# A graph layer's gather stage: groups of eight blocks per tile, and at most one of four and one of two

### Which function is being tuned?

```python
h = layernorm(x)
out = h @ root + bias
for r in range(8):
    mask = (edge_type == r)
    sums = segment_sum(h[src] * mask[:, None], dst, num_segments=1250)
    cnt = segment_sum(mask, dst, num_segments=1250)
    out = out + (sums / maximum(cnt, 1)[:, None]) @ weight[r]
z = concatenate([out, h], axis=1) @ w_gate + b_gate
x = x + tanh(out) * z + h * (1 - z)
# then a mixture of experts: 8 experts, top 2, hidden 512, with layer norms
```

### What was edited?

A tile's blocks are counted in pairs. As many groups of eight as fit are taken, then one group of four if the count asks for it, then one group of two. The program handles 34 groups of eight, ten of four and ten of two: 332 blocks in 54 groups. A group of eight is worked as two halves of four into the same banks of PSUM and is flushed once. There are still 44 passes: 34 with one group of eight, five with two groups of four, and five with two groups of two (passes 8, 19, 30, 41 and the last). The sort finds for each edge, group and tile which kind it belongs to. Core of the diff:

```diff
@@ -23,8 +23,12 @@
 EC = -(-EDGES // EP)
 PAD_DST = P * 4096
 GROUP = 4
-GROUPS = (EDGES + TILES * (GROUP * P - 1)) // (GROUP * P)
-BLOCKS = GROUPS * GROUP
+LONG, SHORT = 2 * GROUP, GROUP // 2
+SIDE_GROUPS = 2 * TILES
+LONG_GROUPS = -(-((EDGES + TILES * (SHORT * P - 1)) // (SHORT * P) - 3 * TILES) // 4)
+GROUPS = LONG_GROUPS + SIDE_GROUPS
+BLOCKS = LONG_GROUPS * LONG + TILES * GROUP + TILES * SHORT
+QUADS = 2 * LONG_GROUPS + SIDE_GROUPS
 BLOCK_T = P
 BLOCKS_T = (2 * N + E * (BLOCK_T - 1)) // BLOCK_T
 TILES_T = BLOCKS_T
@@ -49,7 +53,7 @@
...
-PASSES = BLOCKS // SLOTS
+PASSES = QUADS // 2
...
@@ -719,26 +730,86 @@
...
-                    link(v.tensor_scalar(t_count, t_count, float(GROUP * P - 1), None, ALU.add))
+                    link(v.tensor_scalar(t_count, t_count, float(SHORT * P - 1), None, ALU.add))
                     link(v.tensor_copy(t_int, t_count))
-                    link(v.tensor_scalar(t_int, t_int, (GROUP * P).bit_length() - 1, None, ALU.logical_shift_right))
-                    link(v.tensor_copy(t_groups, t_int))
+                    link(v.tensor_scalar(t_int, t_int, (SHORT * P).bit_length() - 1, None, ALU.logical_shift_right))
+                    link(v.tensor_scalar(t_bit, t_int, 1, None, ALU.bitwise_and))
+                    link(v.tensor_copy(t_odd, t_bit))
+                    link(v.tensor_scalar(t_int, t_int, 1, None, ALU.logical_shift_right))
+                    link(v.tensor_scalar(t_bit, t_int, 1, None, ALU.bitwise_and))
+                    link(v.tensor_copy(t_mid, t_bit))
+                    link(v.tensor_scalar(t_int, t_int, 1, None, ALU.logical_shift_right))
+                    v.tensor_copy(t_groups, t_int)
+                    v.memset(t_mid_start, 0.0)
+                    v.memset(t_odd_start, 0.0)
                     link(v.memset(t_start, 0.0))
                     for t in range(1, TILES):
+                        v.tensor_tensor(t_mid_start[:, t:t + 1], t_mid_start[:, t - 1:t], t_mid[:, t - 1:t], ALU.add)
+                        v.tensor_tensor(t_odd_start[:, t:t + 1], t_odd_start[:, t - 1:t], t_odd[:, t - 1:t], ALU.add)
                         link(v.tensor_tensor(t_start[:, t:t + 1], t_start[:, t - 1:t], t_groups[:, t - 1:t], ALU.add))
 
-                    link(v.scalar_tensor_tensor(out=t_off, in0=t_start, scalar=float(GROUP * P), in1=t_off,
+                    v.tensor_tensor(mid_used, t_mid_start[:, TILES - 1:TILES], t_mid[:, TILES - 1:TILES], ALU.add)
+                    link(v.tensor_tensor(long_used, t_start[:, TILES - 1:TILES], t_groups[:, TILES - 1:TILES], ALU.add))
...
+                def owners():
...
+                    v.memset(mid_tile, 0.0)
+                    v.memset(odd_tile, 0.0)
                     link(v.memset(l_tile, 0.0))
                     for t in range(1, TILES):
+                        v.scalar_tensor_tensor(out=mid_tile, in0=side_mid, scalar=t_mid_start[:, t:t + 1], in1=mid_tile,
+                                               op0=ALU.is_ge, op1=ALU.add)
+                        v.scalar_tensor_tensor(out=odd_tile, in0=side_odd, scalar=t_odd_start[:, t:t + 1], in1=odd_tile,
+                                               op0=ALU.is_ge, op1=ALU.add)
                         link(v.scalar_tensor_tensor(out=l_tile, in0=group_f, scalar=t_start[:, t:t + 1], in1=l_tile,
                                                     op0=ALU.is_ge, op1=ALU.add))
...
                 def positions(first, last):
                     for t in range(first, last):
                         link(v.tensor_scalar(e_mask, e_tile, float(t), None, ALU.is_equal))
                         link(v.tensor_tensor_scan(e_scan, e_ones, e_mask, 0.0, ALU.mult, ALU.add))
+                        v.tensor_scalar(e_tail, e_scan, t_mid_at[:, t:t + 1], t_mid_shift[:, t:t + 1], ALU.is_gt, ALU.mult)
+                        link(v.tensor_scalar(e_last, e_scan, t_odd_at[:, t:t + 1], t_odd_shift[:, t:t + 1], ALU.is_gt, ALU.mult))
+                        link(v.tensor_tensor(e_scan, e_scan, e_tail, ALU.add))
+                        link(v.tensor_tensor(e_scan, e_scan, e_last, ALU.add))
                         link(v.scalar_tensor_tensor(out=e_scan, in0=e_scan, scalar=t_off[:, t:t + 1], in1=e_mask,
                                                     op0=ALU.add, op1=ALU.mult))
                         link(v.tensor_tensor(e_pos, e_pos, e_scan, ALU.add))
...
@@ -790,7 +861,7 @@
...
-                        (HIST_CHUNK + 2, 4): [records], (LOOK_CHUNK, 0): [table]}
+                        (HIST_CHUNK + 2, 4): [records], (HIST_CHUNK + 2, 6): [owners], (LOOK_CHUNK, 0): [table]}
@@ -863,6 +934,33 @@
...
+        SHORT_PASSES = (*PIECES_AT, PASSES - 1)
+        MID_PASSES = tuple(i - 1 for i in SHORT_PASSES)
+        KIND = [SHORT if i in SHORT_PASSES else GROUP if i in MID_PASSES else LONG for i in range(PASSES)]
+        BASE = {LONG: 0, GROUP: LONG_GROUPS * LONG, SHORT: LONG_GROUPS * LONG + TILES * GROUP}
+        NUMBER = {LONG: 0, GROUP: LONG_GROUPS, SHORT: LONG_GROUPS + TILES}
+        taken = {kind: 0 for kind in BASE}
+        OWNER, BEGINS, ENDS, PAIR, FIRST, COLUMN, pair = [], [], [], [], [0], [], -1
+        for i in range(PASSES):
+            for h in range(2):
+                kind = KIND[i]
+                begins, ends = kind < LONG or h == 0, kind < LONG or h == 1
+                n, part = taken[kind], h * GROUP if kind == LONG else 0
+                pair += begins
+                OWNER.append(NUMBER[kind] + n)
+                BEGINS.append(begins)
+                ENDS.append(ends)
+                PAIR.append(pair)
+                at = BASE[kind] + n * kind + part
+                COLUMN += range(at, at + min(kind, GROUP))
+                FIRST.append(len(COLUMN))
+                taken[kind] += ends
+        assert sorted(COLUMN) == list(range(BLOCKS))
+
+        def size_of(g):
+
+            return FIRST[g + 1] - FIRST[g]
+
...
@@ -928,57 +1026,62 @@
...
-                def lane_distance(j):
-
-                    if j % GROUP == 0 and j >= GROUP:
-                        act.wait_ge(hot_done, j // GROUP)
-                    act.activation(apart[:, j % GROUP, :], lanes[:, :], ACT.Square, bias=sort_local[:, j:j + 1], scale=-1.0)\
+                def lane_distance(g, k):
+
+                    if k == 0 and g >= 1:
+                        act.wait_ge(hot_done, g)
+                    at = COLUMN[FIRST[g] + k]
+                    act.activation(apart[:, k, :], lanes[:, :], ACT.Square, bias=sort_local[:, at:at + 1], scale=-1.0)\
                         .then_inc(apart_done, 1)
 
                 def one_hot(g):
 
-                    act.wait_ge(apart_done, GROUP * (g + 1))
+                    n = size_of(g)
+                    act.wait_ge(apart_done, FIRST[g + 1])
                     if g >= 2:
-                        act.wait_ge(pe_done, GROUP * (g - 1))
-                    act.activation(hot[:, g % 2, :, :], apart[:, :, :], ACT.Relu, bias=1.0, scale=-1.0).then_inc(hot_done, 1)
+                        act.wait_ge(pe_done, FIRST[g - 1])
+                    act.activation(hot[:, g % 2, 0:n, :], apart[:, 0:n, :], ACT.Relu, bias=1.0, scale=-1.0).then_inc(hot_done, 1)
 
...
-                        if b % 2 == 1 and pieces:
-                            c, q = pieces[b // 2]
+                        if pieces:
+                            c, q = pieces[n]
                             act.wait_ge(mm_done, c * TILES)
                             hi_piece(act, c, 0, q)
-                        act.wait_ge(landed[b], PLACED[b] + 16 * i + 16)
+                        act.wait_ge(landed[b], PLACED[b] + 16 * (j // SLOTS) + 16)
                         if j >= 2:
                             act.wait_ge(hi_used, j - 1)
                             act.wait_ge(lo_done, j - 1)
                         act.activation(y_hi[:, j % 2, :], slot_of(b).bitcast(F32), ACT.Copy,
-                                       scale=sort_recip[:, j:j + 1]).then_inc(hi_done, 1)
-                        if j + GROUP < BLOCKS:
-                            lane_distance(j + GROUP)
-                            if j % GROUP == GROUP - 1:
-                                one_hot(j // GROUP + 1)
+                                       scale=sort_recip[:, COLUMN[j]:COLUMN[j] + 1]).then_inc(hi_done, 1)
+                        if g + 1 < QUADS:
+                            if k < size_of(g + 1):
+                                lane_distance(g + 1, k)
+                            if k == size_of(g) - 1:
+                                for late in range(size_of(g), size_of(g + 1)):
+                                    lane_distance(g + 1, late)
...
@@ -995,31 +1098,32 @@
...
-                    v.wait_ge(pe_done, GROUP * g + GROUP)
-                    tile = v.value_load(group_tile[0:1, g:g + 1], min_val=0, max_val=TILES - 1)
-                    accumulate(ACC_NO[g], acc[:, bass.ds(tile, 1), :].rearrange("p o n -> p (o n)"),
```

(118 more changed lines are left out.)

10 lines of the change are left out of this document (8 added, 2 removed).

### Where does the old version spend its time?

How to read it: one execution, slowest core, us unless ns; L and a number is a source line. 1 busy time by engine, 2 the same in 40 slices (tenths; PEclk the granted TensorE clock), 3 DMA queues, 4 the chain that set the end, 5 groups by cost and what they waited for, 6 DMA issues and landing times. The chain is left out here.

```text
span 2191.1 us, 28288 instructions
## 1 busy us (share of the span) xinstructions
PE 2031.3 (93%) x9505; PEld 1608.8 (73%) x9505; DVE 1294.1 (59%) x2246; ACT 997.8 (46%) x1546; POOL 938.7 (43%) x821
## 2 busy tenths in 40 slices
PE   7999999999999999999899899999799669999970
PEld 6777778778888888877677677677488558888860
DVE  8578488832222222139999999999888742222215
ACT  3211122222222222249999999999743313333322
POOL 0000044565655555337777788788400022221212
PEclk9999999999999999999999999999999879999995
DMA  5223487777777778679988898897265479998449
GB/s 186 99 81 134 140 270 254 260 250 255 253 252 252 257 259 256 228 236 316 328 272 315 308 332 312 311 314 270 79 182 183 165 296 322 331 309 289 97 75 187
DMA packets 159792, 521.03 MB, mean 238 GB/s; under 512 B 33628, under 2 KB 34012, under 8 KB 157616
## 3 DMA queue, kind: packets, MB, share of 16 engines
q1 hardware_dynamic: 85616, 310.54, 40.5%
q0 software_dynamic: 74048, 208.88, 31.8%
HBM read 394.35 MB, written 154.71 MB: 251 GB/s over the span
## 5 line engine op out<-in xcount | busy, mean ns | idle before, releaser
L208 PE MATMUL psum<-w_hi,xnT_hi 128*128 128x512 f32 (+1 forms) x1592 | 419.1, 398 | 5.0 <-PEq L225 2.5
L208 PE MATMUL psum<-w_lo,xnT_hi 128*128 128x512 f32 (+1 forms) x1592 | 421.5, 395 | 0.0
L208 PE MATMUL psum<-w_hi,xnT_lo 128*128 128x512 f32 (+1 forms) x1592 | 413.6, 394 | 0.0
L846 POOL DMA_INDIRECT sorted_rows<-acc x313 | 344.6, 1101 | 116.7 <-issue 84.7
L573 ACT ACTIVATE work<-psum 128x512 f32<-128x512 f32 (+1 forms) x150 | 89.8, 598 | 663.4 <-PE psum L208 663.4
L208 PEld LDWEIGHTS psum<-w_lo,xnT_hi 128*128 128x128 f32 (+1 forms) x1592 | 296.6, 186 | 73.4
L208 PEld LDWEIGHTS psum<-w_hi,xnT_lo 128*128 128x128 f32 (+1 forms) x1592 | 294.7, 186 | 72.3
L208 PEld LDWEIGHTS psum<-w_hi,xnT_hi 128*128 128x128 f32 (+1 forms) x1592 | 291.6, 186 | 74.3 <-issue 4.1
L930 POOL DMA_INDIRECT w_hi<-y_rows,sort_row x176 | 237.9, 1352 | 67.0 <-issue 42.7
L930 POOL DMA_INDIRECT w_lo<-y_rows,sort_row x176 | 232.0, 1318 | 65.6 <-issue 46.3
L1012 DVE SCALAR_TENSOR_TENSOR w_hi<-w_hi,sort_recip,y_hi 128x1024 fp32r<-128x1024 f32 x176 | 223.6, 1282 | 26.2 <-ACT y_hi L976 21.4
(11 more groups left out here) (312 smaller groups left out, 2623.8 us busy)
## 6 DMA issues: line engine op xcount, KB each, us to landing
split_experts<-acc SPq DMA_DIRECT2D x128, 512.0 KB, 4.2
ring<-split_experts SPq DMA_DIRECT2D x16, 4096.0 KB, 16.6
w_raw<-in_wchunks SPq DMA_DIRECT2D x86, 512.0 KB, 4.9
y_rows<-work SPq DMA_DIRECT2D x144, 256.0 KB, 3.0
acc<-in_wchunks SPq DMA_DIRECT2D x64, 512.0 KB, 5.9
work<-local_rows SPq DMA_DIRECT2D x26, 384.0 KB, 4.1
sum_rows<-work SPq DMA_DIRECT2D x22, 256.0 KB, 3.0
acc<-in_bias SPq DMA_DIRECT2D x10, 512.0 KB, 5.3
```

Of the source, the lines that this page charges most:

```text
L208: i = pe.matmul(to[:rm, :], x_[:, k, m * P:m * P + rm], w_[:, s, k * HALF:(k + 1) * HALF], start=(n == 0), stop=(n == 3 * KD - 1))
L846: pool.indirect_dma_start(sorted_dram, IndirectOffsetOnAxis(ap=e_dest[:, c:c + 1], axis=0), e_rec[:, c, :], None, bounds_check=BLOCKS * P ...
```

### How long did it take before?

| what | before |
|---|---|
| time, median of three runs | 2202.74 us (2202.08 to 2203.47) |
| the profiled execution's own time | 2193.12 us |
| its span | 2191.1 us |
| TensorE matmul (PE) busy | 2031.3 us (93%) |
| VectorE (DVE) busy | 1294.1 us (59%) |
| ScalarE (ACT) busy | 997.8 us (46%) |
| GpSimd (POOL) busy | 938.7 us (43%) |
| first and last gather of rows start | 961.6 and 1561.1 us |
| low parts, VectorE, 352 in all | 1281 to 1282 ns each |
| flushes and the root products' additions, VectorE, 970 to 1560 us | 105, mean 1113 ns |
| splits of a weight piece, VectorE, low part | 1222 ns each |
| high parts, ScalarE, 352 in all | 1141 to 1143 ns each |

### What was predicted before the run?

TensorE was taken to be last in the 39 gather passes with products, VectorE in the five short ones. Terms -16 - 5.4 - 2 + 3 = -20.4 us gave 2182 us, range 2172 to 2191.

### What happened to the run time?

Run time stayed within half a per cent, down by 0.41%.

| | before | after |
|---|---|---|
| time, median of seven runs each | 2202.08 us (2191.26 to 2206.98) | 2189.39 us (2183.77 to 2195.86) |
| ratio | | 0.9959, 95% interval 0.994 to 0.9978 |
| the profiled execution | 2193.12 us | 2189.39 us |
| its span | 2191.1 us | 2187.6 us |
| mean granted clock of TensorE | 0.965 | 0.954 |

By the ratio the kernel is 9.0 us faster (4.8 to 13.2); the two medians are 12.7 us apart, inside that interval. 20.4 us were forecast.

A forecast was written before the change was run, and what follows sets the result against it.

The forecast's parts named there:

- The four short passes with weights: Gather stage: four low parts fewer save 4.8 us, later piece loads give back 0.8; 4 us each, 16 us saved.
- The sort: Before the gathers: about 28 us more VectorE work between 113 and 264 us, hardly seen by TensorE; counted as nothing.
- The full passes: 34 gather passes lose one flush, some 38 us of VectorE, nearly all off the path; 2 us saved.
- The last pass: End of the gather stage: 12.5 us becomes 7.1 with four blocks and still two flushes; 5.4 us saved.
- The clock: Around the short passes: a thinner pass may lengthen TensorE's low granted clock; 3 us lost in all.
- The strongest way to slower: Full blocks saturate the DMA engines, 34 gather passes stretch by 1 us each: 2216 us; slower given 0.02.

The follow-up runs named there:

- first trace: The kernel before, unchanged, in its first profiled execution: 2193.12 us, span 2191.1 us.
- second trace: The kernel before, run again unchanged for another trace: 2197.74 us, ratio 0.9993 to the kernel before; span 2196.6 us.

### Why was the prediction wrong?

The direction was right, the size was not: 20.4 us were forecast, the kernel is 9.0 us faster. Two terms failed: a delay that was given back as 0.8 us a pass was much longer, and added work that was taken to be off the path was on it.

**The four short passes with weights: 16 us forecast, about 4 measured. This is the main cause.** The forecast held that VectorE sets such a pass (18.6 us for the first), that four low parts fewer save 4.8 us, and that 0.8 us for a later reload is all that comes back. The four passes themselves did fall, by 14.8 us, but the passes before them grew by 7.2 us and those behind them by 3.4, where the forecast had nothing for the first and at most its 3 us of clock for the second. For the pass also carries a chain of its own: last product with the old weights, split of piece one, reload of its raw buffer, split of piece three, piece four, first product with the new weights. There are only two raw buffers for four pieces, and none of these steps gets shorter with fewer blocks. With eight blocks the chain was nearly hidden behind VectorE's work, and ScalarE waited for the reload 5.5 us in the whole stage, 2.1 at most (first trace); with four it sets the end, and ScalarE waits 15.8 us in the stage, 3.94 in the first such pass. Over the first three chunks the stretch from last old to first new product fell from 58.7 only to 54.3 us. With the reloads cut to 8 of 1024 columns it fell to 47.5 us, and the kernel took 2178.40 us where the changed one takes 2189.39. Even so small a load took up to 5.7 us to land beside the gathers, so the reload was shortened by this and not removed: 7.0 of the 15.8 us of waiting were left.

The order in ScalarE decides only where the wait shows: with a piece for every block, the first split stands ahead of the first block and waits 2.42 us for the last old product, and the pass before each short one grew by up to 2.0 us. That looks like a second loss of 7 us, and is not: with the block's high part first the passes before the short ones were 7.7 us shorter and the short ones 7.0 us longer, and the kernel took 2189.89 us. With the small reloads as well, the order gave 2.9 us in these passes and nothing in the kernel's time (2178.88 us). What sets the 45.8 us that the three stretches still take then was not tested.

**The sort: nothing forecast, 5.6 us measured.** The forecast read a wait of 9.4 us of VectorE at the end of the one-hots as slack for all the added work. But 4.6 us of that slack were still there afterwards, and TensorE was late all the same. The added work, 24 us of VectorE between 60 and 280 us, comes in lumps: a tile's positions take 4.2 us instead of 2.3, three tiles at once. VectorE's lead is eight batches of one-hots, and the lumps used it up in the middle, long before the slack at the end. TensorE waited two times 0.68 us for one-hots and then ran sixteen products at a lower clock, 3.5 us in that tile, and a tile at 263 us lost 1.3 us to such waits. With the same work spread one tile at a time, 4.7 us came back and the kernel took 2183.15 us.

**The full passes: 2 us forecast, 5.6 measured.** The forecast saw TensorE at 13.85 of 14 us and called the removed flush hidden. It was in the passes with gate products (13.2 us before and after). In those with root products, where VectorE also adds the products, a pass fell from 13.40 to 12.99 us. With the flushes put back alone, these passes were at 13.4 again and the kernel at 2194.46 us. A share of 99% on one engine beside 96% on another does not tell which is last; taking away work of one of them does.

**The last pass: 5.4 us forecast, 5.3 measured.** It has no products and no weights, and the sum of VectorE's steps, two low parts of 1.2 us and a flush of 1.13, was the step of a group, 3.5 us.

**The clock: 3 us allowed.** TensorE's granted clock averages 0.58 over 1084 to 1098 us, where it was 0.88 over 1078 to 1092 us before (second trace). The pass behind a short one took 0.7 to 1.3 us more than before, 3.4 in all; that is already counted in the 4 us above, and how much of it is the clock's was not measured by itself.

**The strongest way to slower,** DMA engines that saturate, did not come: full gate passes ran at a DMA share of 0.96 and kept 13.2 us.

The Trainium skill, "Perfetto Trace Analysis", Optimization Strategy, says that a gap that keeps repeating on the engine that should be saturated can mean too few buffers. The trace fits this: TensorE stood 25.1 us in 11 waits for high parts in the stage, up to 4.6 us, and ScalarE, which makes them, 15.8 us for the reload into one of two raw buffers. That more buffers would take these waits away, no run shows. "DMA: Bandwidth & Descriptors" of the Trainium skill, Anatomy of one DMA, fits 2.0 us plus the bytes over 436e3 for one transfer that GpSimd issues, which gives an estimate of 3.2 us for a piece of 512 KB; here, issued by SyncE and beside the gathers, the two pieces that the first short pass waits for took 6.8 us in the median, and the measured time decides.

### What carries over to other kernels?

When work is taken out of a stage, list every chain that crosses it, with its latencies, and not only the engines' sums: what was hidden behind the removed work comes out, here a reload through two buffers. Slack counts where the work is put: compare each lump with the consumer's lead at that moment, not the total with the idle time at the end. And where a wait is removed by changing an order, follow it to the next place that needs the same data before counting it as won.

### What did the runs show of the hardware?

Two waits of 0.68 us within 2.2 us of TensorE were followed by sixteen products in 5.3 us instead of 3.75, with the mean granted clock of 170 to 225 us at 0.97 instead of 1.00: the slower products cost about as much as the waits themselves. In the first short pass two one-hot matmuls took 1.22 us instead of 0.63 to 0.73, from the second block to the pass's end, behind waits of TensorE of up to 4.11 us. The granted clock has two levels, 1.2 and 2.4 GHz, so the 0.58 is a mean of both; "TensorE: Matmul & The Clock Gate" of the Trainium skill has the same two levels in Part 1, on the clock gate.

The two loads of 128 rows that a short pass waits for took 6.8 us to land with 512 KB each, and still 3.5 us (pass 8) and 4.8 us (pass 30) with 4 KB each, beside the gathers of rows: half of this latency or more is not the bytes.

Without any change to it, the start up to the second tile's turning took between 57.3 and 59.0 us in eight traces, and the last 28% of the span (behind the gather stage) 615.8 us in one trace of the kernel before, 620.4 in the other and 620.1 to 624.9 in the six of the changed code: a spread as large as what the change brought.
